# All ten tiles normalised ahead of the edge chunks, with the first encoder products beside their turning

## The edit

- Five input buffers instead of four, used in turn by all ten loads of x; the encoder's weights come in four parts between the loads of tiles 2 to 6.
- VectorE: statistics of tile t + 1 go ahead of the finish of tile t, in two sets of small buffers; tiles 0 to 3 come before the window set-up, then the hots of chunks 0 to 3, then tiles 4 to 9.
- ScalarE: the root of tile t + 1 goes ahead of the copies of tile t. The zeroing is two pieces on GpSimd, eight at first on ScalarE, ten among the tiles; weights of chunks 0 to 3 are applied after tiles 7 to 9.
- TensorE: all ten tiles are turned in a row; tiles 4 to 9 use banks 4 to 7. Beside tiles 3, 5 and 7 go the products for k = 0 to 3 of the first four encoder groups, four groups accumulating at a time (16 products). The other 168 dense products are strewn among the 160 chunks, over four banks instead of three.
- GpSimd makes one small bf16 product after its all-reduce.

```diff
+POOL_ZEROS = 2
+ZEROS_AT = {0: (10, 11), 1: (11, 12), 2: (12, 13), 3: (13, 17), 4: (17, 18), 5: (18, 19), 6: (19, 20)}
+WEIGH_AT = {7: (0,), 8: (1,), 9: (2, 3)}
+XIN = 5
+WENC_PARTS = 4
+BESIDE = {3: (0, 8), 5: (8, 12), 7: (12, 16)}
+SPREAD = 16
...
+def dense_at(i):
+    if i < SPREAD:
+        return i % MB, i // MB
+    if i < MB * KD:
+        n, k = divmod(i - SPREAD, KD - SPREAD // MB)
+        return n, SPREAD // MB + k
...
+def issued(c):
+    return SPREAD + c * (DENSE - SPREAD) // CH
...
-            for t in range(EARLY):
-                sp.dma_start(xin[t], x_t[:, t, :]).then_inc(ld_x[t], 16)
-            sp.dma_start(wenc, wenc_t.rearrange("(k p) m -> p k m", p=128)).then_inc(ld_enc, 16)
...
+            for t in range(NT):
+                if t >= XIN:
+                    sp.wait_ge(ln_out, t - XIN + 1)
+                sp.dma_start(xin[t % XIN], x_t[:, t, :]).then_inc(ld_x[t % XIN], 16)
+                if 2 <= t < 2 + WENC_PARTS:
+                    i = t - 2
+                    k = slice(i * KD // WENC_PARTS, (i + 1) * KD // WENC_PARTS)
+                    sp.dma_start(wenc[:, k, :], wenc_k[:, k, :]).then_inc(ld_enc[i], 16)
...
+            pool.tensor_tensor(warm_b[0:TN, :], identb[0:TN, 0:2], ones[0:TN, 0:1].to_broadcast([TN, 2]), ALU.mult)
...
+            def first_norms(t0, t1):
+                first_variance(t0)
+                for t in range(t0, t1):
+                    if t + 1 < t1:
+                        first_variance(t + 1)
+                    inverse_deviation(t, t % 2)
+                    if t >= 2:
+                        dve.wait_ge(turned, 2 * t - 2)
+                    normalise(first_y[t % 2], xin[t % XIN], t % 2)
+            first_norms(0, EARLY)
...
             set_window(0)
-            dve.wait_ge(turned, 2 * EARLY)
-            for c in range(CH + SLOTS - 1):
-                if c < CH:
+            for c in range(SLOTS):
+                hots(c, c)
+            first_norms(EARLY, NT)
+            for c in range(SLOTS - 1, CH + SLOTS - 1):
+                if SLOTS <= c < CH:
                     hots(c, c % SLOTS)
...
-                for t, at_chunk in LN_AT.items():
-                    if c == at_chunk:
-                        dve.wait_ge(ld_x[t % 2], 16 * (t // 2))
-                        variance(xin[t % 2], t)
-                    if c == at_chunk + 1:
-                        inverse_deviation(t)
-                        dve.wait_ge(turned, 2 * t)
-                        normalise(y[0], xin[t % 2])
...
-            for t in range(EARLY):
-                root(t)
-                for half in range(2):
-                    turned_copy(t, half, 2 * (t % 2) + half)
-                zero(8 + 3 * t, 11 + 3 * t)
...
+            root(0)
+            for t in range(NT):
+                if t + 1 < NT and t + 1 != EARLY:
+                    root(t + 1, (t + 1) % 2)
+                for half in range(2):
+                    turned_copy(t, half, (4 if t >= EARLY else 0) + 2 * (t % 2) + half)
+                zero(*ZEROS_AT.get(t, (0, 0)))
+                for c in WEIGH_AT.get(t, ()):
+                    weigh(c, c, c)
+                if t + 1 == EARLY:
+                    root(EARLY)
...
+            for t in range(NT):
+                pe.wait_ge(ln_out, t + 1)
+                if t >= 2 and t != EARLY and t != EARLY + 1:
+                    pe.wait_ge(turned_out, 2 * t - 2)
+                b = (4 if t >= EARLY else 0) + 2 * (t % 2)
+                turn(first_y[t % 2], (b, b + 1), turned)
+                for i in range(*BESIDE.get(t, (0, 0))):
+                    dense_product(i)
             for c in range(CH):
                 if c >= SLOTS:
                     pe.wait_ge(chunk_added, c - SLOTS + 1)
+                elif c % 2 == 0:
+                    pe.wait_ge(turned_out, 2 * NT - 2 + c)
                 chunk_product(c % SLOTS, c)
-                for i in range(c * DENSE // CH, (c + 1) * DENSE // CH):
+                for i in range(issued(c), issued(c + 1)):
                     dense_product(i)
-                for t, at_chunk in LN_AT.items():
-                    for half in range(2):
-                        if c == at_chunk + 2 + half:
-                            turn_beside(t, half)
```

More of the change, by code:

```diff
@@ L50 @@
 EARLY = 4
-LN_AT = {t: 4 + 4 * (t - EARLY) for t in range(EARLY, NT)}
 STARTS = 8
 ZERO = 1275
+POOL_ZEROS = 2
[5 more added lines that the diff above has]
+SPREAD = 16
 STAGED = 5
@@ L70, in group_end @@
 def group_end(n):
+    if n < MB:
+        return SPREAD + (KD - SPREAD // MB) * (n + 1)
     return KD * min(n + 1, ENC) + MB * max(n + 1 - ENC, 0)
+def dense_at(i):
[4 more added lines that the diff above has]
+        return n, SPREAD // MB + k
+    if i < ENC * KD:
+        return divmod(i, KD)
+    j, k = divmod(i - ENC * KD, MB)
+    return ENC + j, k
+def issued(c):
+    return SPREAD + c * (DENSE - SPREAD) // CH
 def tiles_for(n):
@@ L148, in build @@
         o_e = aligned(o_d + NT * H)
-        xin = [at(o, D) for o in (o_e, o_e + D, o_d + D, o_d + 2 * D)]
+        xin = [at(o, D) for o in (o_e, o_e + D, o_e + 2 * D, o_d + D, o_d + 2 * D)]
+        first_y = [at(o_d + b * D, D) for b in (3, 4)]
         y = [at(o_e + (2 + b) * D, D) for b in range(2)]
@@ L223, in build @@
         win_start = sb("win_start", [128, NWIN])
-        st = sb("st", [128, 12])
-        mv = sb("mv", [128, 2])
-        std = sb("std", [128, 1])
+        st = sb("st", [128, 2 * 12])
+        mv = sb("mv", [128, 2 * 2])
+        std = sb("std", [128, 2])
+        rstd = sb("rstd", [128, 2])
         warm = sb("warm", [128, 1])
-        rstd = sb("rstd", [128, 1])
+        warm_b = sb("warm_b", [128, 2], BF16)
         eps = sb("eps", [128, 1])
@@ L252, in tile_of @@
             return a[:, bass.ds(t, 1), :].rearrange("p a d -> p (a d)")
-        ld_edges, ld_enc, ld_conv, ld_lin, ld_dec = (sem("ld_edges"), sem("ld_enc"), sem("ld_conv"),
-                                                       sem("ld_lin"), sem("ld_dec"))
-        ld_x = [sem(f"ld_x{b}") for b in range(EARLY)]
+        ld_edges, ld_benc, ld_conv, ld_lin, ld_dec = (sem("ld_edges"), sem("ld_benc"), sem("ld_conv"),
+                                                        sem("ld_lin"), sem("ld_dec"))
+        ld_enc = [sem(f"ld_enc{i}") for i in range(WENC_PARTS)]
+        ld_x = [sem(f"ld_x{b}") for b in range(XIN)]
         ld_staged, ld_X = sem("ld_staged"), [sem(f"ld_X{i}") for i in range(NT - STAGED)]
@@ L313, in _ @@
             sp.dma_start(e_w, edge_w).then_inc(ld_edges, 16)
-            for t in range(EARLY):
-                sp.dma_start(xin[t], x_t[:, t, :]).then_inc(ld_x[t], 16)
-            sp.dma_start(wenc, wenc_t.rearrange("(k p) m -> p k m", p=128)).then_inc(ld_enc, 16)
[L317 to L320, removed]
+            wenc_k = wenc_t.rearrange("(k p) m -> p k m", p=128)
+            for t in range(NT):
[6 more added lines that the diff above has]
+                    sp.dma_start(wenc[:, k, :], wenc_k[:, k, :]).then_inc(ld_enc[i], 16)
+            sp.dma_start(benc_c[0:TN, :], benc).then_inc(ld_benc, 16)
             sp.dma_start(bg_row[0:TN, :], bg.partition_broadcast(TN)).then_inc(ld_small, 16)
@@ L390, in _ @@
             pool.memset(ones[:], 1.0).then_inc(consts, 1)
+            for i in range(POOL_ZEROS):
+                pool.memset(at(i * ZERO, ZERO), 0.0).then_inc(matrices_zero, 1)
             pool.memset(magic[:, 0:1], MAGIC).then_inc(consts, 1)
@@ L404, in _ @@
             pool.partition_all_reduce(reduced, extremes, TN, bass.bass_isa.ReduceOp.max).then_inc(prep_max, 1)
+            pool.wait_ge(consts, 8)
+            pool.tensor_tensor(warm_b[0:TN, :], identb[0:TN, 0:2], ones[0:TN, 0:1].to_broadcast([TN, 2]), ALU.mult)
             pool.wait_ge(npass_set, 1)
@@ L481, in _, with variance, inverse_deviation, normalise @@
         def _(dve):
[L482 to L488, removed]
+            ln_steps = [0]
+            def variance(xt, b=0):
+                s = 12 * b
+                dve.bn_stats(st[0:TN, s:s + 6], xt[:, 0:HALF]).then_inc(ln_step, 1)
+                dve.bn_stats(st[0:TN, s + 6:s + 12], xt[:, HALF:D]).then_inc(ln_step, 1)
+                ln_steps[0] += 2
+                dve.wait_ge(ln_step, ln_steps[0])
+                dve.bn_aggr(mv[0:TN, 2 * b:2 * b + 2], st[0:TN, s:s + 12]).then_inc(ln_var, 1)
+            def inverse_deviation(n, b=0):
                 dve.wait_ge(ln_std, n + 1)
-                dve.reciprocal(rstd[0:TN, :], std[0:TN, :]).then_inc(ln_step, 1)
-                dve.wait_ge(ln_step, n * 3 + 3)
+                dve.reciprocal(rstd[0:TN, b:b + 1], std[0:TN, b:b + 1]).then_inc(ln_step, 1)
+                ln_steps[0] += 1
+                dve.wait_ge(ln_step, ln_steps[0])
             def stats(xt, n):
-                variance(xt, n)
+                variance(xt)
                 inverse_deviation(n)
-            def normalise(dst_ap, xt):
-                dve.tensor_scalar(dst_ap, xt, mv[0:TN, 0:1], rstd[0:TN, :],
```

(68 more changed lines are left out.)

## The program it belongs to

```python
x = x + gnn0(layernorm(x))            # the change acts in here
x = x + int8_product(layernorm(x), rhs)
x = x + gnn1(layernorm(x), edges)     # four steps of attention over the edges
x = x + ffn(layernorm(x))

def gnn0(x):                          # x 1250 x 1024, 20000 edges sorted by target
    h = sigmoid(x @ wenc.T + benc)    # 1250 x 500
    h2 = h @ conv_weight
    agg = segment_sum(h2[src] * edge_weight[:, None], dst, 1250)
    return (agg + h @ lin_weight.T) @ wdec.T + bdec
```

## Baseline

| | before |
|---|---|
| time, median of 3 runs | 1264.51 us (1263.94 to 1265.29) |
| the profiled execution's own time | 1264.99 us |
| its span | 1263.2 us |
| TensorE matmul busy, whole span | 1152.6 us (91%) |
| VectorE, ScalarE, GpSimd busy | 773.4, 544.9, 439.7 us |
| TensorE's granted clock, mean | 0.972 |
| first chunk's product on TensorE | 45.7 us |
| last chunk's product | 266.8 us |

### Profiler output for the unedited kernel

The page is one execution under the profiler, slowest core; times in us unless marked ns, Lnnn a source line. Parts: engine busy times, 40 slices in busy tenths (PEclk is TensorE's granted clock), DMA queues, the critical chain, the costliest instruction groups (busy, mean ns, idle before and its releaser), DMA issues. The chain is left out here.

```text
span 1263.2 us, 17028 instructions
## 1 busy us (share of the span) xinstructions
PE 1152.6 (91%) x5732; PEld 873.3 (69%) x5732; DVE 773.4 (61%) x1457; ACT 544.9 (43%) x1034; POOL 439.7 (35%) x391
## 2 busy tenths in 40 slices
PE   1579999999999899979989999897899999999994
PEld 1345655655544455547867788675899998999994
DVE  4567877853546777777787988956542356532221
ACT  7566666632027611044463444534543325433210
POOL 0113333363065101144555455664133332333330
PEclk9999999999999999989999999898799999999997
DMA  5110000023223200010000000100122221222223
GB/s 147 43 47 33 2 32 8 28 74 109 82 86 112 83 25 0 13 53 1 1 17 1 0 0 0 33 0 1 34 67 84 66 67 53 82 84 67 84 93 120
DMA packets 19692, 60.98 MB, mean 48 GB/s; under 512 B 1764, under 2 KB 5413, under 8 KB 19629
## 3 DMA queue, kind: packets, MB, share of 16 engines
q1 hardware_dynamic: 19629, 60.18, 14.4%
HBM read 55.06 MB, written 5.12 MB: 48 GB/s over the span
## 5 line engine op out<-in xcount | busy, mean ns | idle before, releaser
L1461 PE MATMUL ps<-x_hi,w_hi 128*128 128x314 f32 (+1 forms) x768 | 240.9, 314 | 7.6 <-DVE x_lo L850 7.4
L1461 PE MATMUL ps<-x_hi,w_lo 128*128 128x314 f32 (+1 forms) x768 | 237.7, 309 | 0.0
L1461 PE MATMUL ps<-x_lo,w_hi 128*128 128x314 f32 (+1 forms) x768 | 237.6, 309 | 0.0
L451 POOL TENSOR_TENSOR m_lo<-m_scratch,m_hi 125x500 fp32r<-125x500 f32 (+1 forms) x120 | 154.4, 1295 | 140.1 <-ACT m_hi L1071 138.8
L456 POOL TENSOR_TENSOR w_lo<-w_raw,w_hi 128x1024 fp32r<-128x1024 f32 x48 | 115.4, 2404 | 242.3 <-ACT w_hi L1062 242.3
L1425 PE MATMUL ps<-g_hi,m_hi 125*125 125x512 f32 x400 | 163.1, 408 | 17.2 <-POOL m_lo L451 12.4
L1425 PE MATMUL ps<-g_lo,m_hi 125*125 125x512 f32 x400 | 160.9, 402 | 0.0
L1425 PE MATMUL ps<-g_hi,m_lo 125*125 125x512 f32 x400 | 160.6, 401 | 0.0
L760 DVE TENSOR_TENSOR m_scratch<-m_scratch,arena_low 125x500 f32<-125x500 f32 (+1 forms) x120 | 132.0, 1120 | 39.3 <-ACT m_scratch L1096 39.2
L1461 PEld LDWEIGHTS ps<-x_hi,w_hi 128*128 128x128 f32 x768 | 146.6, 191 | 10.8 <-DVE x_lo L850 5.5
L1461 PEld LDWEIGHTS ps<-x_lo,w_hi 128*128 128x128 f32 x768 | 147.2, 192 | 0.0
(11 more groups left out here) (156 smaller groups left out, 1835.0 us busy)
## 6 DMA issues: line engine op xcount, KB each, us to landing
w_raw<-in_W_ffn SPq DMA_DIRECT2D x48, 512.0 KB, 3.5
arena_high<-in_x SPq DMA_DIRECT2D x10, 500.0 KB
arena_high<-in_rhs SPq DMA_DIRECT2D x8, 512.0 KB, 4.3
arena_low<-in_rhs SPq DMA_DIRECT2D x8, 512.0 KB, 3.5
arena_low<-in_x SPq DMA_DIRECT2D x1, 2500.0 KB
arena_low<-in_x SPq DMA_DIRECT2D x5, 500.0 KB
out_x<-arena_low SPq DMA_DIRECT2D x1, 2500.0 KB
arena_high<-in_W SPq DMA_DIRECT2D x1, 2048.0 KB, 9.0
```

The lines of the kernel that those rows point to most:

```text
L451: pool.tensor_tensor(m_lo[0:TN, p % RING, m], m_scratch[0:TN, p % RING, m], m_hi[0:TN, p % RING, m].bitcast(F32), ALU.subtract).then_inc(l ...
L1461: last = pe.matmul(bank(2 * b + g, cn, 128), lhs[b][:, w], rhs_s[operand][:, k, c0:c0 + cn], start=(k == 0 and j == 0), stop=(k == KD - 1 ...
```

## A guess before measuring

TensorE was nearly full only late in the first 267 us, and tile order decides how early that stretch begins. Gains 19 + 7 less 2 for the later start give 24 us less: 1240.5 us, 8 times in 10 between 1231 and 1252.

## Timing with the edit

The edit saved 1.8% of the run time.

| | before | after |
|---|---|---|
| time, median | 1264.22 us (1263.6 to 1265.29, 4 runs) | 1241.13 us (1237.57 to 1244.59, 4 runs) |
| ratio | | 0.9821, 95% interval 0.9805 to 0.9836 |
| the profiled execution's own time, its span | 1264.99, 1263.2 us | 1244.59, 1242.8 us |
| TensorE busy | 1152.6 us (91%) | 1153.2 us (93%) |
| fourth product of chunk 0 | 46.3 us | 59.0 us |

The kernel is 23.1 us faster. The profiled execution of after is the slowest of its four, so the two profiled executions lie only 20.4 us apart.

A forecast was written before the change was run, and what follows sets the result against it.

The forecast's parts named there:

- the start of the loop: Front, ahead of chunk 0: ten tiles loaded, normalised and turned first; chunk 0 at about 48 us, 2 later than before.
- the two terms of its shortening: Loop over 160 chunks: 19 us from moving the six normalisations out, 7 us from 16 encoder products beside the turning.
- The six normalisations out of the loop: Early loop: 41 chunks at 1.81 us each beside normalisations, 1.27 later; 22 us lost, 19 counted as gain.
- The 16 products beside the turning: Front: sixteen of 96 encoder products moved beside the turning; up to 18 us together, 7 counted as gain.
- GpSimd's first product: Ahead of chunk 0: it waited 30.6 us for nothing shown; an earlier small product takes this away.
- The rival for a slower end: Front: turning takes 7 us a tile, chunk 0 near 75 us, time about 1267.5 us; chance of slower 0.03.

## Review

### Why the time fell by 23 us, and where the prediction was right and wrong

The forecast was 1240.5 us, from a gain of 24; the kernel took 1241.13 and gained 23.1. That the total is right within 1 us is luck: the start of the loop was missed by 11 us, and the two terms of its shortening were together 10 us too small, the other way.

**Main cause: the loop over 160 chunks went from 220.5 to 184.7 us.** In it 160 chunks of edges are prepared while TensorE also works off the encoder's products; before, six of the ten tiles of x were normalised and turned in it too. With all ten tiles moved ahead of it, but the 16 products and three banks as before, the loop took 196.1 us and the kernel 1253.03; with the 16 encoder products ahead of it as well, 184.7 and 1241.13. A start 12.7 us later took a part of this back.

**The six normalisations out of the loop: forecast 19 us, measured 24.4.** The step compared 1.81 us a chunk beside the normalisations with 1.27 later. The mechanism held: TensorE was not full beside them and is full without them. It was mis-sized in two ways. Of the 22 us that this comparison gave, 3 were not counted, as lost to a lower clock and the start whatever the order; but with the order alone changed TensorE is full from the first chunk at a granted clock of 1.00, so they were won too. And the late 1.27 us a chunk was too slow a measure. It divided 147.00 us by the 116 chunks whose preparation began in them; preparation runs up to four chunks ahead and ends first, and TensorE finished 119 chunks in that time, 1.24 us each. The early chunks are a little cheaper still: with nothing normalised beside them the first 40 took 48.1 us, 1.20 each, while the other 120 took 148 us in both kernels.

The 24.4 us lie in the first 40 chunks, and the traces divide them: 11.7 us in which TensorE stood idle, some 5 of transposes moved out, and some 8 (what is left, an estimate) for work at its lower clock. That clock shows at the loop's start, where the first three chunks took 6.0 us against 3.4, and after idle stretches: the granted clock was 0.68 on average from 80 to 84 us, after TensorE had worked 2.22 of the 4 us before. Started after ten tiles, the loop ran at 1.00 throughout its first 40 chunks. A part of the idle time hangs on waits for ScalarE. Before, VectorE stood 14.1 us in the loop for ScalarE's roots, which stood behind the copies of the tile before, and three of the five behind a load of the root's table as well: seven table loads of 1.28 us stood in the old loop, as roots and sigmoids took turns, and one in the new. Awaiting each root one chunk later in the old kernel, with all the work left in place, cut the waits to 6.5 us, its loop by 6.0 and the time by 3.6. What the table loads alone cost was not tried, nor the roots ahead or the zeroing apart from the order of the tiles.

**The 16 products beside the turning: forecast 7 us, measured 11.4 to 12.0 in the loop.** Putting them back among the chunks made the loop 12.0 us longer and the kernel 10.9 us slower, since it then began 1.8 us earlier. The forecast held them worth less than half of an upper bound of 18 us because VectorE was thought near its limit; it was busy 112.87 of 147.00 us, and that left room. The bound itself was too high: it added the busy times of a product's two instructions, 562 ns each, and these overlap; four products in a row took 2.97 us. In a loop where TensorE is full, work taken off TensorE counted in full at this pace, 0.7 us a product. A fourth accumulation bank made no difference that can be told (1253.03 against 1251.98 us).

**The start of the loop: forecast 2 us later, measured 12.7 us later.** This is the step that failed. It said that the bytes of x and of the encoder's weights would be in after 35 to 38 us, "at the 235 GB/s that a full queue moved". That rate was read between 10 and 15 us of the kernel before, where the 128-row load of the weights was in flight. A tile of x has 125 rows, and where x is loaded alone the trace shows a DMA share of 0.32 and about 130 GB/s. The kernel before had shown it already, in this window:

```profile
30.00:35.00 5.00, 0.00 (x0) 0.00 (x0) 0.85 (x2) 4.08 (x5) 0.00 (x0) 1.00 0.32 131
```

The 5.12 MB of x alone take 39 us at 130 GB/s (estimate), and the weights' transfers lay between them; the last tile landed at 54.2 us. With each tile loaded as 112 and 13 rows the share rose to 0.95 where x is loaded alone (242 GB/s) and to 1.05 beside the weights, chunk 0 came at 47.7 us, close to the 48 that was forecast, and the kernel took 1229.31 us. Of the 12.7 us, 1.7 to 1.8 belong to the 16 products: without them ahead chunk 0 came at 57.2 to 57.3 us. The Trainium skill ("DMA: Bandwidth & Descriptors", "Why a DMA increments its semaphore by 16 and not by 1") says that a transfer uses the largest number of engines up to 16 that divides its outermost dimension, on both sides. That rule gives 5 of 16 for 125 rows, a share of 0.31, and 16 for 112 rows (13 for 13); the traces agree, with 0.32 and 0.95.

**GpSimd's first product.** The forecast said that a small earlier product removes the delay ahead of GpSimd's first product, and it does: alone in the old kernel it brought the loop's start from 46.3 to 41.9 us and 3.5 us of the time. In the changed kernel GpSimd's first product is done by 36 us and the loop begins at 58.7, so the small product can hardly matter there; the changed kernel without it was not tried.

**The rival for a slower end**, ten tiles turned at 7 us each and chunk 0 at 75 us, did not come. The last tiles are 3.7 to 3.9 us apart, and what spaces them is their loads: with the loads split the first four tiles are turned 2.2 to 2.7 us apart, where the kernel before took 7.3 for each.

**Nothing was given back later.** From chunk 159 to the end, the profiled executions of all seven kernels of this study (before, after and the five experiments) take 994.8 to 999.6 us; before is 996.4 and after 999.1. A difference of 2.7 us lies inside this spread.

### What to carry to other kernels

A total can be right with two errors in it, here 11 us too few for the start and 10 too few for the loop's shortening; look at the start and the length of the stage apart, and give each term its own experiment. Count the pace of a stage by the step that ends it, not by one that runs ahead. Read a transfer rate where that very transfer runs alone, with the DMA share beside it: 0.32 at full demand says that most of the engines do nothing, and the number of rows is the first thing to look at. Work that makes three engines wait for one another is worth moving ahead of a loop that can keep TensorE full: here 24.4 us of the loop for 11.0 us of later start. A root or other small step of ScalarE belongs ahead of its longer copies in the program's order, and steps of two different functions are better grouped than taken in turns: the old loop held seven table loads, the new one holds one.

### What the runs showed of the hardware

A load of 125 rows kept the DMA engines at a share of 0.32 and moved about 130 GB/s; the same tiles as 112 and 13 rows reached 0.95 and 242 GB/s. For three lines of code that was worth 11.8 us.

TensorE's granted clock fell to its lower level, 0.50 of 2.4 GHz, in the front of the changed kernel. Windows of after:

```profile
33.00:41.00 8.00, 7.96 (x16) 4.12 (x17) 6.87 (x21) 5.09 (x6) 1.54 (x4) 1.00 0.32 127
41.00:45.00 4.00, 1.03 (x9) 0.78 (x7) 2.06 (x5) 2.51 (x4) 0.00 (x0) 0.93 0.32 130
45.00:47.00 2.00, 1.68 (x8) 1.68 (x9) 0.66 (x2) 0.54 (x1) 0.00 (x0) 0.50 0.32 133
47.00:50.00 3.00, 3.00 (x7) 1.54 (x6) 1.94 (x5) 1.97 (x4) 0.00 (x0) 0.50 0.33 132
```

TensorE had been full until 41 us, then worked 1.03 of 4 us while it waited for a tile, and came back at 1.2 GHz. The same eight transposes show it in the timeline of after, on both sides of the fall:

```profile
41.01 1.02 PE L1248 MATMUL ps<-ident,arena_high 125*128 125x125 f32 x8
...
45.33 1.93 PE L1248 MATMUL ps<-ident,arena_high 125*128 125x125 f32 x8 [3.29 <-DVE arena_high L540]
```

The loads set the pace here, so the slower products probably cost little; that was not measured apart. With the loads split the same dip appears (0.77 on average from 30 to 45 us) in a kernel that is 11.8 us faster. The first tiles of both kernels also take 1.90 to 1.93 us for their eight transposes, under a granted clock that the windows give as 1.00: in the first stretch of a trace the durations are the better witness.
